# Graph attention, two layers: transposes and weighing one step later in the software pipeline

**Profiler page.** One profiled execution on the slowest core, in us unless ns is written; L12 is line 12 of the kernel. 1 busy time (PEld: TensorE's weight loads), 2 busy tenths in 40 slices (PEclk: granted clock), 3 DMA queues, 4 the chain that ended last, 5 costly groups with the idle time before them and its releaser, 6 DMA issues.

```text
span 2453.8 us, 49623 instructions
## 1 busy us (share of the span) xinstructions
PE 2256.4 (92%) x13632; PEld 1539.5 (63%) x13632; DVE 1959.1 (80%) x5048; ACT 1914.7 (78%) x4568; POOL 1480.7 (60%) x1822
## 2 busy tenths in 40 slices
PE   6999999999999999999489999999999999999997
PEld 4566666656666665665366676666666666666665
DVE  4877878777777877777388888888888888888885
ACT  5888888878888887888377778877788787877775
POOL 5334434233443433341188888888888888888886
PEclk9999999999999999999799999999999999999998
DMA  6676787777678777676557686667776677766854
GB/s 188 191 191 192 198 236 196 201 203 186 196 201 236 194 206 199 181 201 190 159 154 192 189 224 178 168 188 215 198 200 158 176 219 194 211 159 176 222 151 132
DMA packets 237918, 469.39 MB, mean 191 GB/s; under 512 B 33872, under 2 KB 86096, under 8 KB 225360
## 3 DMA queue, kind: packets, MB, share of 16 engines
q1 hardware_dynamic: 237648, 466.23, 69.3%
HBM read 189.27 MB, written 125.83 MB: 128 GB/s over the span
## 4 chain that ended last, share of the span: by engine, by line
PE 14%; DVE 9%; POOL 8%; issue 8%; ACT 5%; SPq 4%; DMA 2%; DVEq 0%; ACTq 0%; POOLq 0%
PE m_ps L890 6%; SPq L400 4%; POOL halves L557 4%; POOL halves L552 3%; PE t_ps L995 3%; DVE pt L856 3%; DVE masked L874 2%; ACT probs L675 2%; PE o_ps L948 2%; PE s_ps L979 2%; DMA qk_stack<-qk_parts 1%; ACT pt L663 1%; DMA pt<-squares_dram 1%; DVE pt L845 1%; DVE total L836 1%
## 5 line engine op out<-in xcount | busy, mean ns | idle before, releaser
L675 ACT ACTIVATE probs<-masked,neg_max 128x512 f32<-128x512 f32 x1536 | 1106.6, 721 | 363.0 <-DVE neg_max L874 357.5
L874 DVE CUSTOM_DVE_ANT_0 masked<-s_ps,bias 128x512 f32<-128x512 f32 x1536 | 1032.9, 678 | 255.1 <-PE s_ps L979 238.7
L995 PE MATMUL t_ps<-ident,probs 128*128 128x128 f32 x4608 | 728.6, 281 | 109.8 <-ACT probs L675 95.3
L995 PEld LDWEIGHTS t_ps<-ident,probs 128*128 128x128 f32 x4608 | 533.8, 142 | 440.0 <-ACT probs L675 324.5
L979 PE MATMUL s_ps<-qk_stack 96*128 96x512 f32 x1536 | 667.0, 436 | 17.0 <-DVE neg_max L874 16.0
L552 POOL TENSOR_TENSOR halves<-masked 128x256 f32<-128x256 f32 x768 | 551.0, 736 | 159.7 <-DVE neg_max L874 144.5
L663 ACT ACTIVATE pt<-t_ps 128x512 f32<-128x512 f32 x816 | 481.9, 591 | 72.4 <-PE t_ps L995 65.8
L948 PE MATMUL o_ps<-pt,v_sb 128*32 128x512 f32 x3072 | 407.9, 604 | 17.4 <-DMA pt<-squares_dram 15.5
L557 POOL TENSOR_TENSOR halves<-halves 128x512 f32<-128x512 f32 (+1 forms) x384 | 388.3, 1011 | 30.1
L543 POOL TENSOR_TENSOR x<-x,update 128x512 f32<-128x512 f32 x48 | 61.6, 1284 | 551.9 <-DVE update L814 551.9
L979 PEld LDWEIGHTS s_ps<-qk_stack 96*128 96x128 f32 x1536 | 291.6, 190 | 146.9 <-DVE neg_max L874 72.1
(11 more groups left out here) (77 smaller groups left out, 3067.6 us busy)
## 6 DMA issues: line engine op xcount, KB each, us to landing
qk_stack<-qk_parts SPq DMA_DIRECT2D x1152, 128.0 KB, 3.0
squares_dram<-pt SPq DMA_DIRECT2D x96, 1024.0 KB, 4.4
pt<-squares_dram SPq DMA_DIRECT2D x384, 256.0 KB, 5.6
bias<-in_adj_dram SPq DMA_DIRECT2D x32, 1024.0 KB, 9.4
x_next<-in_x_dram SPq DMA_DIRECT2D x64, 192.0 KB, 6.1
x<-in_x_dram SPq DMA_DIRECT2D x64, 192.0 KB, 3.0
between_dram<-x SPq DMA_DIRECT2D x64, 192.0 KB, 2.1
x_next<-between_dram SPq DMA_DIRECT2D x64, 192.0 KB, 6.3
```

The costliest lines, as they stand in the source:

```text
L675: nc.scalar.activation(probs[:, n % 4, :], masked[:, n % 4, :], ACT.Exp, bias=neg_max[:, g.slot(), u, t:t + 1], scale=-1.0, accum_out=sums ...
L874: nc.vector.tensor_tensor_reduce(out=masked[:, n % 4, :], in0=s_ps[:, n % 2, :], in1=bias[:, g.slot(), t, :], scale=negate, scalar=BIG, op ...
L995: last = nc.tensor.transpose(t_ps[:, m % T_BANKS, c * P:(c + 1) * P], probs[:, n % 4, c * P:(c + 1) * P], ident[:])
```

**Timings so far.**

| | before |
|---|---|
| time, median of 3 runs | 2456.72 us (2452.86 to 2460.68) |
| profiled execution | 2455.58 us, span 2453.8 us |
| granted TensorE clock, mean | 0.978 |
| PE busy | 2256.4 us, 92% |
| DVE busy | 1959.1 us, 80% |
| ACT busy | 1914.7 us, 78% |
| POOL busy | 1480.7 us, 60% |
| instructions | 49623 |

**Reference program.**

```python
# B, N, D, H = 16, 512, 384, 12; head size 32; all float32
h = maximum(layernorm(x), 0)
q, k, v = heads(h @ Wq + bq), heads(h @ Wk + bk), heads(h @ Wv + bv)
scores = q @ k^T / sqrt(32) + beta * adj
scores = where(adj > 0, scores, -9e15)
x = x + heads_joined(softmax(scores) @ v)                 # first layer

h = maximum(layernorm(x), 0)
q, k, v = heads(h @ Wq.T), heads(h @ Wk.T), heads(h @ Wv.T + bv)
scores = q @ k^T * 384**-0.5 + (adj + adj)
scores = where(any(scores != 0, axis=-1), scores, -inf)
x = x + nan_to_num(softmax(scores)) @ v (heads joined) @ Wo.T + bo   # second layer
```

**Modification.** In the first layer the transposes stand three steps behind the scores in place of two (TensorE's transposes and ScalarE's copies), and VectorE's copies and squares four steps in place of three. In the second layer both keep their lags. The weighing goes one step later in both layers, and with it the copy of its result (`LAG_COPY`); turning and scaling of that result stay (`LAG_OUT`, `LAG_NORM`), and so do all steps of the side work. Which engine turns or copies which tile is written as a string now and is the same as before. The number of instructions and their sizes do not change.

```diff
-LAG_TURN = 2
-LAG_DVE_COPY = 3
+LAG_TURN = (3, 2)
+LAG_DVE_COPY = (4, 3)
 LAG_TOTAL = T + 3
-LAG_WEIGH = (19, 21, 23, 25)
-LAG_COPY, LAG_OUT, LAG_NORM = 26, 29, 31
+LAG_WEIGH = (20, 22, 24, 26)
+LAG_COPY, LAG_OUT, LAG_NORM = 27, 29, 31
+WAYS = ("ssssaadaadaadaad", "ssssaaadaaadaaad")
 
 def turner(layer, n):
-    m = n % GT - T
-    if m < 0:
-        return "squares"
-    return "act" if (m % 3 != 2 if layer == 0 else m % 4 != 3) else "dve"
+    return {"s": "squares", "a": "act", "d": "dve"}[WAYS[layer][n % GT]]
...
-                    at = tile_of(step, g, LAG_TURN)
+                    at = tile_of(step, g, LAG_TURN[layer])
                     if at and at[1] in tiles_of["act"]:
...
-                    at = tile_of(step, g, LAG_DVE_COPY)
+                    at = tile_of(step, g, LAG_DVE_COPY[layer])
                     if at and at[1] in tiles_of["dve"]:
...
-                    at = tile_of(step, g, LAG_TURN)
+                    at = tile_of(step, g, LAG_TURN[layer])
                     if at and at[1] in BY_PE:
```

**Outcome.** Faster: a run takes 2.9% less time than it did.

The changed kernel takes 2386.80 us (median of 4 runs, 2385.36 to 2388.44) against 2457.27 us before: a ratio of 0.9714, 95% interval 0.9697 to 0.9731, 70 us faster. The profiled execution has a span of 2383.6 us.

A forecast was written before the change was run, and what follows sets the result against it. The prediction took TensorE, busy 92% of the span, to bound both layers. It summed 30 us gained in the first layer and 16 us lost in the second to 14 us gained: 2443 us, 2424 to 2468 in 8 cases of 10.

The forecast's parts named there:

- the direction: Whole kernel: faster by over 0.3% at chance 0.57, within 0.3% at 0.21, slower at 0.22.
- the first mechanism: First layer, transposes: asking for an exponential one step older removes most of 54 us of TensorE's waits.
- waits of the scores for the masking: First layer: part of the removed waits returns in front of scores, for masking two steps earlier; no separate size given.
- the waits for VectorE's copies: First layer, transposes: these bank waits, 5.4 us or 6 us scaled to the layer, keep their distance and stay.
- the waits for the placed squares: First layer: weighing moves with the transposes, so these 12.5 us of waits stay.
- The first layer's gain: First layer: 30 us gained, after some waits return for the masking and lighter steps meet the side work elsewhere.
- the price of a wait: TensorE, in program order: every wait before an instruction is time lost; for the first layer's exponentials, 54 us scaled.
- The prediction's remark that weighing only moves along: First layer: weighing moves with the transposes, leaving 12.5 us for the placed squares; second layer: only the weighing moves.
- The second layer: Second layer: weighing meets side parts, masking comes late, 37.7 us for exponentials may grow a third to half; 16 us lost.
- clumps: Second layer, steps 6, 8, 10, 38, 40, 42: scores, transposes, weighing and side matmuls together, neighbours little; counter-case 38 us more.
- The strongest counter-case: Both layers: second's waits double, 38 us more; first's merely move to masking, 25 us gained; 2470 us, no own chance.

**Why the direction was right and the size wrong.**

**The main cause of the 70 us.** In the first layer a transpose on TensorE asked for an exponential that ScalarE had made only two steps earlier, and everything behind it in program order waited with it. Moving only the transposes and the copies out of their banks one step later (with the first quarter of the weighing, which needs those copies; VectorE's squares, the rest of the weighing and the result's copy as they were) brought the kernel to 2375.1 us against 2459.2 for the kernel before, timed beside it, and the first layer from 1098.6 to 1022.3 us. That is all of the change's gain and more. The visible waits for the exponentials in that layer, 50.8 us, went to 0. The order of work matters as the cause says: with every lag as before and only TensorE's side parts issued ahead of the transposes in the first layer, the kernel took 2432.0 us and these waits were 15.1 us. The greater distance loosens the other direction too, since ScalarE stands still for a transpose before it can copy it and go on to the next exponential: these waits of ScalarE were 48.5 us before, 17.0 us after the change, and none are left in the kernel of 2375.1 us. No run separates the two directions.

**The direction and the first mechanism** were right: the prediction said that these waits would mostly go, that some would come back as waits of the scores for the masking, and they did (6.7 to 31.5 us). It also said that the waits for VectorE's copies stay, and they nearly did (5.8 to 4.7 us). It was wrong to keep the waits for the placed squares, which fell from 13.1 to 4.4 us.

**The first layer's gain was put at 30 us and is 63.0 us.** The idle part alone came to 31.8 us (79.5 to 47.7), close to the 30, but partly by luck: 8.7 us of it are the waits for the squares that were said to stay. The step that failed is the price of a wait, and the missing term is the busy part: TensorE's busy time in the layer fell by 31.2 us for the same matmuls, from 1019.1 to 988.0 us. The prediction priced a wait by the idle time in front of it and nothing else. Here the waits cost more, in two ways:

- The granted clock. Before, it was 0.98 over the layer; in one graph it stood at 0.50 for about 3.5 us, right after waits of 0.39, 0.35 and 1.16 us within four microseconds, and side matmuls took 0.63 us in place of 0.39. After, it is 1.00. Added up over stretches of 4 us, the 1.2 GHz level held for 40.4 us of the layer before, 6.8 us with the result's copy alone moved, and never after the change. Three other kernels that keep part of the waits but hardly any of the low clock tell its size. With the result's copy on ScalarE alone moved out of the crowded step, the busy time was 1005.5 us at a clock of 1.00; with the weighing moved as well 1006.8 us; both some 13 us under 1019.1. With matmuls that nobody reads put into the gap, the clock was 1.00 too, the busy time rose by 4.2 us for 18 us of such matmuls, and the kernel was 10.6 us faster in spite of them. The clock thus makes about 10 to 14 us; this is an estimate, as each of these kernels shortens the waits as well.
- The rest of the 31.2 us, about 18 us, is for the most part not the clock: the kernel with only the result's copy moved has a clock of 1.00 already (6.8 us at the low level are left, an estimated 3 us), and its busy time is still 17.5 us above that of the changed kernel (1005.5 against 988.0). It is probably waiting that the row of idle time hides, because the matmul before it is still recorded as busy. The rows of the weight loads below point to it: the first layer's loads for the transposes waited 174.6 us for the exponentials before and 67.0 us after, with 161.5 us where only the result's copy was moved. In one graph before the change, a group of four transposes lasted 0.66 us at full clock where its weight load had waited 0.84 us for the exponential and TensorE's own row had no idle time at all, and the next group 0.60 us where the load had not waited. That hidden waiting makes the 18 us is read from these rows; no run isolates it.

The weight loads of the first layer before, after, and with only the result's copy moved (total us, times, longest):

```profile
PEld t_ps L995 <- ACT probs L675: 174.6, 248, 1.5
PEld t_ps L996 <- ACT probs L676: 67.0, 81, 0.8
PEld t_ps L995 <- ACT probs L675: 161.5, 273, 1.0
```

The Trainium skill's "TensorE: Matmul & The Clock Gate", in its section on HAM oscillation, prices the low clock at the throttled time times (1 - 1.2/2.4). By that rule the 40.4 us at 1.2 GHz make an estimate of 40.4 x 0.5 = 20 us. The runs show somewhat less: moving the result's copy alone took 33.6 us of the low clock away, 17 us by the rule, and the busy time fell by 13.6 us. The Trainium skill's page "TensorE: Matmul & The Clock Gate" says in Part 2, on what happens when you issue a matmul, that matmuls stay in program order and only weight loads are pulled ahead. The trace agrees: five side matmuls behind a 1.16 us wait were ready for its last 0.65 us and started only after the transposes.

**Why the wait sat where it did** was also left out. In step 26 ScalarE's work ahead of the exponential holds the copy of the weighed result, 0.57 us, and TensorE has a light step just then. Moving that copy alone gave 2419.5 us against 2459.2. The change moves it too, but the distance makes it superfluous: distance alone with the copy left gains 66.1 us in the first layer, the copy and weighing alone 28.3 us, both 63.0 us. The prediction's remark that weighing only moves along missed this second, separate cure in the same diff.

**The second layer was put at 16 us lost and gained 4.6 us.** The prediction said that weighing on steps with side parts would make clumps and that the waits for the exponentials would grow by a third to a half. They fell, 41.8 to 28.2 us, and those for the masking rose from 3.7 to 14.6 us; in all TensorE idled 49.1 us in place of 57.2. The likely reason is that two neighbouring steps hold the same work as before, so an exponential has as much TensorE time as ever to get ready; a full step next to a light one is harmless while the distance is two. That is argued. Which part of the diff gives the 4.6 us is open: the layer took 1196.6 us with the result's copy alone moved, and 1196.3 us with only the first quarter of the weighing moved in it. Two kernels that leave this layer as it was took 1200.8 and 1203.0 us in it, so the gain is about twice the spread of unchanged ones.

**The strongest counter-case**, clumps doubling the second layer's waits and the first layer's waits merely moving to the masking (2470 us), did not happen: 24.8 us of waits for the masking came back against 50.8 us that went.

**Parts of the change that do not help.** Squares on VectorE one step later: the first layer takes 1032.5 us with them moved and 1022.3 without. The weighing one step later beside the moved copy, at a distance of two: 3 us more in the first layer (1067.1 against 1070.3). Its last three quarters and the copy one step later, at a distance of three: 3 us more again (1032.5 against 1035.6). These are single traces each; the timed ratios point the same way without being clear of each other.

**What to carry to other kernels.**

On an engine that works in program order, look for a wait with work behind it that is ready or nearly so, and ask both ends: can the consumer stand a step later, and what stands ahead of the producer in its fullest step. When TensorE is the bound, price such a wait at more than its idle row: here 32 us less idle time came with 31 us less busy time, part of it clock and the rest probably hidden waiting. Two cures of one wait do not add, so sum them by the wait they remove and not by the edits.

**What the runs showed of the hardware.**

- TensorE's granted clock fell to its 1.2 GHz level after several short waits, none over 1.16 us, in a stretch where it was busy 1.29 of 2 us and then 0.90 of 2 us; with the last wait at 0.67 us (1.60 and 0.98 us busy of 2) it stayed at 2.4 GHz in 14 of 16 graph-long stretches, and fell in 2 behind nearly the same waits (0.39, 0.34 or 0.35, and 0.67 us). Before, it fell in 12 of 16. So 0.57 us of ScalarE's work, moved by one step, decided it in most graphs and not in all.
- One longer wait did it as well. With the transposes and VectorE's squares one step later and the weighing mostly early, no transpose of the first layer waited for an exponential, but the clock fell to 1.2 GHz behind a wait of 2.18 us and again behind one of 2.45 us for the placed squares, for 10.2 us in all.
- Matmuls without use, issued where TensorE would wait anyway, made the kernel 10.6 us faster (ratio 0.9962, 0.9947 to 0.9977).
